# Inverse roots by a power operation on GpSimd in place of a root on ScalarE and a guard and reciprocal on VectorE

**Profiler page.** One profiled execution on the slowest core, in us unless ns is written; L12 is line 12 of the kernel. 1 busy time (PEld: TensorE's weight loads), 2 busy tenths in 40 slices (PEclk: granted clock), 3 DMA queues, 4 the chain that ended last, 5 costly groups with the idle time before them and its releaser, 6 DMA issues. The chain is left out here.

```text
span 1654.7 us, 25053 instructions; the slowest of 8 cores (1605.1 to 1654.7 us)
## 1 busy us (share of the span) xinstructions
PE 1314.3 (79%) x8628; PEld 811.6 (49%) x8628; DVE 867.0 (52%) x1912; ACT 792.3 (48%) x1454; POOL 248.0 (15%) x140
## 2 busy tenths in 40 slices
PE   4796869984979888898889989988945487968864
PEld 1784744442546455373553643734722244635843
DVE  4432434434844673956839538566324595434342
ACT  3212331123857664855748448456423485714342
POOL 1310000000013430703307006033000000001010
PEclk8775768876979898998998778987755698958795
DMA  2000035002000020020200200202016620400000
GB/s 53 11 1 1 1 98 165 1 2 75 2 1 1 1 81 1 0 80 0 80 0 0 80 0 0 80 0 80 0 38 196 190 85 2 157 1 1 1 1 2
DMA packets 42364, 64.79 MB, mean 39 GB/s; under 512 B 7239, under 2 KB 33729, under 8 KB 40849
## 3 DMA queue, kind: packets, MB, share of 16 engines
q1 hardware_dynamic: 41057, 63.36, 12.4%
q10 hardware_dynamic: 1232, 0.50, 0.1%
HBM read 52.78 MB, written 11.08 MB: 39 GB/s over the span
## 5 line engine op out<-in xcount | busy, mean ns | idle before, releaser
L1899 POOL TENSOR_TENSOR cosed<-cosed,sined 128x1024 f32<-128x1024 f32 (+1 forms) x48 | 106.7, 2223 | 408.0 <-DVE sined L1869 408.0
L1471 PE MATMUL ps<-work,prob 128*128 128x128 f32 (+1 forms) x768 | 123.5, 287 | 17.6 <-ACT prob L1509 10.1
L1471 PEld LDWEIGHTS ps<-work,prob 128*128 128x128 f32 (+1 forms) x768 | 97.4, 150 | 59.1 <-ACT prob L1509 36.7
L1739 PE MATMUL ps<-Wqkv,shifted 128*128 128x512 f32 x192 | 111.4, 716 | 18.9 <-PEq L145 18.1
L1810 ACT COPY values<-ps 64x512 f32<-64x512 f32 x192 | 111.4, 580 | 11.4 <-PE ps L1748 9.5
L1748 PE MATMUL ps<-Wqkv,shifted 128*64 128x512 f32 x384 | 111.3, 683 | 3.1 <-ACT values L1810 3.1
L1535 DVE TENSOR_REDUCE top<-ps 128x1 f32<-128x512 f32 (+1 forms) x128 | 72.7, 580 | 62.8 <-PE ps L1462 62.8
L1509 ACT ACTIVATE prob<-ps,top 128x154 f32<-128x154 f32 (+1 forms) x192 | 83.7, 495 | 22.0 <-DVE top L1535 21.5
L1462 PE MATMUL ps<-keys,queries 72*128 72x512 bf16 x128 | 53.2, 426 | 44.7 <-DMA keys<-keys_parts 26.6
L1436 ACT COPY turned<-ps 128x512 f32<-128x512 f32 (+1 forms) x128 | 73.8, 578 | 22.3 <-PE ps L1471 21.8
L1754 PEld LDWEIGHTS ps<-work,cosed 128*128 128x128 f32 x384 | 48.1, 157 | 70.0 <-issue 28.0
(11 more groups left out here) (519 smaller groups left out, 2871.7 us busy)
## 6 DMA issues: line engine op xcount, KB each, us to landing
Wqkv<-in_L_ffn_Wqkv SPq DMA_DIRECT2D x7, 1536.0 KB, 9.1
relative<-rows SPq DMA_DIRECT2D x32, 288.0 KB, 4.9
window<-relative SPq DMA_DIRECT2D x16, 512.0 KB, 6.9
table<-in_c_xpos SPq DMA_DIRECT2D x7, 512.0 KB, 7.2
Wo<-in_L_ffn_Wo SPq DMA_DIRECT2D x6, 512.0 KB, 4.9
gate<-in_L_ffn_gate SPq DMA_DIRECT2D x9, 256.0 KB, 6.7
up<-in_L_ffn_up SPq DMA_DIRECT2D x9, 256.0 KB, 7.2
down<-in_L_ffn_down SPq DMA_DIRECT2D x9, 256.0 KB, 7.7
```

The source lines that it names most:

```text
L1471: mm = nc.tensor.transpose(turned_at(i)[:, g, k, :], prob[:, i % PR, g, a:a + m], core.const["ident"])
L1739: mm = nc.tensor.matmul(made(kind)[:, BLK * half:BLK * half + BLK], xs[:, WIN + P * t:WIN + P * t + P], Wqkv[:, INNER * kind + BLK * half: ...
L1899: nc.gpsimd.tensor_tensor(cosed[:, s % 4, 0:width], cosed[:, s % 4, 0:width], sined[:, 0:width], ALU.add).then_inc(added, 1)
```

**Starting point.**

| what | us or share |
|---|---|
| median of three runs (lowest, highest) | 1606.86 (1606.26, 1608.65) |
| span of the profiled execution, slowest of 8 cores | 1654.7 |
| TensorE busy | 1314.3 (79%) |
| VectorE busy | 867.0 (52%) |
| ScalarE busy | 792.3 (48%) |
| GpSimd busy | 248.0 (15%) |
| root of the lengths, ScalarE, 48 times | 10.4 |
| ScalarE table loads at the helper that brings a table, 28 times | 35.9 |

**Reference program.**

```python
def _layernorm(x, axis=-1, eps=1e-05):
    m = jnp.mean(x, axis=axis, keepdims=True)
    v = jnp.var(x, axis=axis, keepdims=True)
    return (x - m) / jnp.sqrt(v + eps)
...
# layer 0, attention (2 heads of 64)
kkh = kkh / jnp.maximum(jnp.linalg.norm(kkh, axis=-1, keepdims=True), 1e-12)
y = ((yh - mu) / jnp.sqrt(var + EPS)).reshape(Bv, Tv, Cv) * ln_w + ln_b
...
# layer 0, cross attention
def rmsnorm(x, gamma):
    n = jnp.linalg.norm(x, axis=-1, keepdims=True) * x.shape[-1] ** (-0.5)
    return x / jnp.maximum(n, RMS_EPS) * gamma
...
# layer 1, feed-forward: six blocks of local attention (16 heads of 64, 512 tokens) and a gated product
def l2norm(t):
    return t / jnp.maximum(jnp.linalg.norm(t, axis=-1, keepdims=True), 1e-12)
q = l2norm(q) * qs
k = l2norm(k) * ksc
q = q * cos * scale + rotate_half(q) * sin * scale
k = k * cos * inv + rotate_half(k) * sin * inv
...
xn = (x - mu) / jnp.sqrt(var + 1e-05) * g + bln
```

**Change tried.** Wherever a root, a guard against small values and a reciprocal were taken, the guard now comes first, on the square, and one GpSimd instruction raises the result to the power -0.5 in place. The guard is on VectorE, but on GpSimd in `local_projections`. The tables that ScalarE brings for the root are no longer brought, and the one at the end of a pass is now that of the exponential. The division by the head width in `head_norms` moves into the scale of the square. The last feed-forward part keeps ScalarE's root.

```diff
-    c["cols"] = np.broadcast_to(np.array([LN_EPS, 6.4e-4, 1.0, 0.0]), (P, 4))
+    c["cols"] = np.broadcast_to(np.array([LN_EPS, 6.4e-4, 1.0, -0.5]), (P, 4))
...
+def inverse_root(core, a):
+
+    power = core.const["cols"][0:a.shape[0], 3:4]
+    if len(a.shape) == 3:
+        power = power.unsqueeze(2)
+    return core.nc.gpsimd.tensor_tensor(a, a, power.broadcast_to(list(a.shape)), ALU.pow)
+
+
...
         @block.scalar
         def _(act):
-            core.bring_table(ACT.Sqrt)
             for k in range(len(blocks)):
                 act.wait_ge(centred, k + 1)
                 nc.scalar.activation(own(square, k), bank(k, 0), ACT.Square, bias=0.0 if bias is None else bias).then_inc(squared, 1)
@@ -429,8 +435,6 @@
                     nc.scalar.activation(own(hold, k), bank(k, 0), ACT.Copy, scale=gain).then_inc(held, 1)
                 else:
                     nc.scalar.activation(own(hold, k), bank(k, 0), ACT.Identity, bias=0.0 if bias is None else bias).then_inc(held, 1)
-                act.wait_ge(var_done, k + 1)
-                nc.scalar.activation(by_tile(std[:, k], k), by_tile(bank(k, 1), k), ACT.Sqrt, bias=eps[0:step]).then_inc(rooted, 1)
             if then:
                 core.bring_table(then)
...
 
+        @block.gpsimd
+        def _(pool):
+            for k in range(len(blocks)):
+                pool.wait_ge(guard_done, k + 1)
+                inverse_root(core, by_tile(std[:, k], k)).then_inc(inverted, 1)
+            pool.wait_ge(inverted, len(blocks))
+
         @block.vector
         def _(dve):
             for k in range(len(blocks)):
-                dve.wait_ge(rooted, k + 1)
-                nc.vector.reciprocal(by_tile(std[:, k], k), by_tile(std[:, k], k)).then_inc(inverted, 1)
+                dve.wait_ge(var_done, k + 1)
+                nc.vector.tensor_scalar(by_tile(std[:, k], k), by_tile(bank(k, 1), k), LN_EPS, None, ALU.add).then_inc(guard_done, 1)
             for k in range(len(blocks)):
                 dve.wait_ge(held, k + 1)
                 dve.wait_ge(spread, k + 1)
...
@@ -720,11 +731,10 @@
                 link(nc.vector.tensor_tensor(c3, c3, mids[:].unsqueeze(2).broadcast_to([P, TILES, P]), ALU.subtract))
                 link(nc.vector.tensor_copy(ends[:].unsqueeze(2), c3[:, :, P - 1:P]))
                 nc.vector.tensor_tensor(dec[:], cum[:], dec[:], ALU.subtract).then_inc(decay_ready, 1)
-
-
-                dve.wait_ge(rooted, 1)
-                link(nc.vector.tensor_scalar(norm, norm, 1e-12, None, ALU.max))
-                nc.vector.reciprocal(norm, norm).then_inc(norms_inverted, 1)
+                dve.wait_ge(norms_done, 1)
+                nc.vector.tensor_scalar(norm, core.bank(0)[:, 0:2 * TILES].rearrange("p (t h) -> p t h", h=2), 1e-24, None, ALU.max).then_inc(guard_done, 1)
+
+
 
 
                 link(nc.vector.tensor_scalar(keff, xa[:], 1.0, vec[:, 4:5], ALU.subtract, ALU.mult))
@@ -746,8 +756,9 @@
             @block.gpsimd
             def _(pool):
 
+                pool.wait_ge(guard_done, 1)
+                inverse_root(core, norm).then_inc(norms_inverted, 1)
                 link = chained(pool, v_mixed)
-
                 link(nc.gpsimd.tensor_tensor(alpha[:], v[:], v[:], ALU.subtract))
                 link(nc.gpsimd.tensor_tensor(alpha[:], alpha[:], xv[:], ALU.mult))
                 link(nc.gpsimd.tensor_tensor(v[:], v[:], alpha[:], ALU.add))
...
             @block.scalar
             def _(act):
-                act.wait_ge(norms_done, 1)
-                nc.scalar.activation(norm, core.bank(0)[:, 0:2 * TILES].rearrange("p (t h) -> p t h", h=2), ACT.Sqrt).then_inc(rooted, 1)
                 act.wait_ge(decay_ready, 1)
...
                     .then_inc(bonus_ready, 1)
+                pool.wait_ge(var_ready, 1)
+                inverse_root(core, var).then_inc(inverted, 1)
+                pool.wait_ge(inverted, 1)
...
-                nc.vector.tensor_scalar(var[:], var[:], 1.0 / D64, None, ALU.mult).then_inc(var_ready, 1)
-                dve.wait_ge(rooted, 1)
-                link(nc.vector.reciprocal(var[:], var[:]))
+                nc.vector.tensor_scalar(var[:], var[:], 1.0 / D64, 6.4e-4, ALU.mult, ALU.add).then_inc(var_ready, 1)
+                dve.wait_ge(inverted, 1)
                 link(nc.vector.tensor_tensor(y3, y3, per(var), ALU.mult))
...
-            @block.scalar
-            def _(act):
-                act.wait_ge(var_ready, 1)
-                nc.scalar.activation(var[:], var[:], ACT.Sqrt, bias=core.const["cols"][:, 1:2]).then_inc(rooted, 1)
...
@@ -1044,19 +1049,21 @@
         @block.scalar
         def _(act):
             for k, (i, lo, hi) in enumerate(pieces):
-                nc.scalar.activation(square[:, k, 0:hi - lo], jobs[i][0][:, lo:hi], ACT.Square).then_inc(squared, 1)
+                nc.scalar.activation(square[:, k, 0:hi - lo], jobs[i][0][:, lo:hi], ACT.Square, scale=scale).then_inc(squared, 1)
+
+        @block.gpsimd
+        def _(pool):
             for k in range(len(pieces)):
-                act.wait_ge(summed, k + 1)
-                nc.scalar.activation(part(k), core.bank(2 * k)[0:step[k], 0:2 * tiles[k]].rearrange("p (t h) -> p t h", h=2), ACT.Sqrt, scale=scale) \
-                    .then_inc(rooted, 1)
+                pool.wait_ge(guard_done, k + 1)
+                inverse_root(core, part(k)).then_inc(inverted, 1)
+            pool.wait_ge(inverted, len(pieces))
 
         @block.vector
         def _(dve):
             for k in range(len(pieces)):
-                dve.wait_ge(rooted, k + 1)
-                nc.vector.tensor_scalar(part(k), part(k), floor, None, ALU.max).then_inc(floored, 1)
-                dve.wait_ge(floored, k + 1)
-                nc.vector.reciprocal(part(k), part(k)).then_inc(inverted, 1)
+                dve.wait_ge(summed, k + 1)
+                nc.vector.tensor_scalar(part(k), core.bank(2 * k)[0:step[k], 0:2 * tiles[k]].rearrange("p (t h) -> p t h", h=2), floor * floor, None, ALU.max) \
+                    .then_inc(guard_done, 1)
...
                     spread(act, nc.scalar.copy, copied_a, i)
-            core.bring_table(ACT.Sqrt)
             act.wait_ge(values_done, kt * H16 // QUAD)
             nc.scalar.copy(summed[:, 0, :], sum_bank(0)).then_inc(summed_a, 1)
...
-            def root(s):
-                act.wait_ge(summed, s + 1)
-                nc.scalar.activation(lengths[:, s % 2, s // 2, :], lengths[:, s % 2, s // 2, :], ACT.Sqrt).then_inc(rooted, 1)
-
...
             for t in range(TILES):
-                root(2 * t)
                 if t + 1 < TILES:
                     make_square(t + 1, 0)
                 copy_values(PER_TILE * t + 2)
-                root(2 * t + 1)
...
-            def invert(s):
-                dve.wait_ge(rooted, s + 1)
-                one = lengths[:, s % 2, s // 2, :]
-                nc.vector.tensor_scalar(one, one, 1e-12, None, ALU.max).then_inc(floored, 1)
-                dve.wait_ge(floored, s + 1)
-                nc.vector.reciprocal(one, one).then_inc(inverted, 1)
-
...
                 nc.vector.reduce_sum(lengths[:, kind, t, :], by_head(square[:, kind, :]), AX).then_inc(summed, 1)
-                if s >= 1:
-                    invert(s - 1)
-                    if s == STEPS - 1:
-                        scale_queries(dve, nc.vector, t, last_queries)
+                if s == STEPS - 1:
+                    scale_queries(dve, nc.vector, t, last_queries)
...
             keys = by_head(cosed[:, last % 4, :])[:, H16 // 2:]
             nc.vector.tensor_tensor(keys, keys, by_head(sined)[:, H16 // 2:], ALU.add).then_inc(last_added, 1)
-            invert(last)
             dve.wait_ge(last_added, 1)
             dve.wait_ge(inverted, STEPS)
...
+            guarded = chained(pool, guard_done)
             for s in range(STEPS):
                 pool.wait_ge(rotated, s + 1)
                 width = INNER // 2 if s == STEPS - 1 else INNER
                 nc.gpsimd.tensor_tensor(cosed[:, s % 4, 0:width], cosed[:, s % 4, 0:width], sined[:, 0:width], ALU.add).then_inc(added, 1)
+                one = lengths[:, s % 2, s // 2, :]
+                pool.wait_ge(summed, s + 1)
+                guarded(nc.gpsimd.tensor_scalar(one, one, 1e-24, None, ALU.max))
+                inverse_root(core, one).then_inc(inverted, 1)
                 if s >= 2 and s % 2 == 0:
                     scale_keys(s // 2 - 1)
...
                             nc.scalar.activation(gelu[0:m, j % 2, :], core.bank(2 * j + 1)[0:m], ACT.Gelu, bias=vec[0:m, 6 + j:7 + j]).then_inc(gelu_done, 1)
 
-                        core.bring_table(ACT.Sqrt)
+                        core.bring_table(ACT.Exp)
```

More of the change, by code:

```diff
@@ L381, in normalise @@
     nc = core.nc
-    eps = core.const["cols"][:, 0:1]
     with ExitStack() as mem:
@@ L388, in normalise @@
         std = core.buffer(mem, [step, len(blocks), 4], "std")
-        block, centred, squared, var_done, rooted, inverted, spread, held, gained, normed = \
```

(18 more changed lines are left out.)

**Effect.** The edit cost 7.4% of the run time.

The changed kernel takes 1727.95 us (median of four runs, 1724.68 to 1826.98) against 1607.76 us before (also a median of four): a ratio of 1.074, 95% interval 1.0714 to 1.0767, which is 115 to 123 us more, 119 in the middle. Runs in which one die was held at a lower clock are left out of every ratio here, and ratios are to runs of the kernel before on the same chip.

What follows compares the result with a forecast made beforehand. The prediction took VectorE to pace the projection loop before and GpSimd after; +11 us in 48 steps, -6 us at pass ends and +5 us in normalisations came to +10 us, 1617 us, range 1590 to 1665.

Steps and rivals of the forecast that it cites:

- the price of the power: Projection loop, GpSimd: the 16-column power has no row and was estimated at 0.6 us, a few times the ordinary operation.
- guard: Projection loop: the 16-column guard moved to GpSimd was to cost about 0.21 us a step.
- add and scale: Projection loop: GpSimd was to carry the add, 2.36 us, and the scale, 1.90 us, in each step.
- gaps: Projection loop: 0.2 us of gaps was counted in GpSimd's step.
- the forecast's own sum: Projection loop: 2.36 + 1.90 + 0.21 + 0.6 + 0.2 = 5.27 us a step, 0.23 us more, +11 us in 48 steps.
- The ends of the passes: End of each of six projection passes: the inverses were to come sooner, by an estimated 1 us, -6 us in all.
- the bottleneck moves from VectorE to GpSimd: Projection loop: GpSimd was to pace the step in VectorE's place, with nearly all of VectorE's 1.69 us gain lost.
- The normalisations: Roughly 19 normalisations: an add and a power replace root, reciprocal and handover, +0.3 us each, +5 us.
- The table loads: ScalarE: the loads removed stand beside waits, so nothing was counted for them.
- The way to the other side: Projection loop: a power no dearer than an ordinary 0.21 us operation gives a 4.88 us step and 1593 us.

**Why the prediction missed the size and had the place.**

The forecast was +10 us, from 1607 to 1617 us. The measured change is +119 us, and about 112 us of it are gone when the projections alone get their old root, guard and reciprocal back (1616.95 us, ratio 1.0041).

- **The cause.** A power of 16 columns by 128 rows takes 2.92 us on GpSimd, and it stands 48 times in a queue that was already busy for 4.26 of 5.03 us. The step becomes 2.35 + 0.25 + 2.92 + 1.90 = 7.42 us, by the timeline 7.40 us. With a product in the same place (0.21 us), which leaves the lengths without their inverse, the step is 4.70 us and the kernel takes 1612.1 us, no different from the kernel before (ratio 1.0004, 0.9966 to 1.0042). So it is what that instruction costs, not where it stands or that there is one more.
- **What failed: the price of the power.** The forecast took it as 0.6 us, about three times an ordinary operation of 16 columns. It is 2.92 us: 159 ns a column on about 0.38 us, some 70 times as much a column as the add. Every other term of the step was near: guard 0.25 us (0.21 forecast), add and scale 2.35 and 1.90 us as before, gaps under 0.1 us (0.2 forecast).
- **That the right price gives nearly the right total is in part luck.** With 2.92 us in the forecast's own sum the step would have been 7.59 us and the total 10 + 48 x 2.32 = 121 us, close to the measured 119. But a pass has seven distances from add to add and not eight, and the first of them grew only from 3.76 to 5.65 us, so that all of them together grew by 97 us (from 203.7 us with the old projections put back to 300.6 us) and not by 122. The ends of the passes, forecast 6 us shorter, are 7 us longer by the same two profiles. The two errors, 25 us too many and 13 us too few, have opposite signs and partly hide each other.
- **What held: the bottleneck moves from VectorE to GpSimd.** VectorE did lose the guard and reciprocal, and its busy time in a pass of the stage fell from 41.67 to 35.07 us. It spends the time waiting for GpSimd's add, 83.8 us in all. The forecast that nearly all of VectorE's gain is lost to the fuller GpSimd was right, and came out stronger: all of it is.
- **VectorE and GpSimd in each other's way.** Before the change the guard on VectorE took 1.44 us while GpSimd added, and ended with that add; where GpSimd was idle it took 0.17 us. So VectorE paced the old step in part by waiting: 2.37 us of add, then 2.67 us of VectorE's reciprocal and products make the 5.04 us. The Trainium skill, "SBUF — State Buffer", section "Who interferes with whom", says that a VectorE operation of this kind, when it runs in a two-port mode, and GpSimd lock each other out. The trace agrees with the lock-out; no run here shows the mode. After the change the two meet in another form at the end of a pass: VectorE scales the last queries in 2.92 us where it took 1.22 us before with GpSimd idle, and GpSimd's half-width add takes 2.24 us instead of 1.27. The Trainium skill, "SBUF — State Buffer", section "Who interferes with whom", also says that a VectorE operation with two inputs in SBUF contends with a GpSimd operation that reads there. The trace agrees: each of these operations has two inputs in SBUF, and both were stretched.
- **The end of a pass.** The forecast took 1 us a pass off, as the inverses would come sooner. They come later: VectorE waits 3.22 us there for the last power, and from the last add to the attention it is 10.40 us after and 9.55 us before in the pass shown above, 0.85 us more.
- **The normalisations.** The forecast for them was +5 us; everything outside the projections measured +7 us (ratio 1.0041, 1.0009 to 1.0074). One in the feed-forward part has 0.47 us more from guard to spread, with the power at 0.70 us (0.5 forecast).
- **The table loads.** The forecast counted nothing for the loads removed from ScalarE. There are 51 on core 5 before and 21 after, of 1.28 us each. No run changes them alone, so their price stays open. One sign that it is small: with the projections put back there is one load more inside each pass than before the change, and at the same clock of 0.96 a pass took 46.04 to 46.23 us, against 46.01 to 46.30 us before.
- **The way to the other side.** A power no dearer than a product was forecast at 1593 us. With a product in every place, and so without the inverse roots, the kernel takes 1587 to 1589 us in two runs: without its price the rearrangement is worth about 20 us, so the price of the power over a product is about 140 us in all.

The end of a pass of the projections, VectorE and GpSimd, in the timeline of the changed kernel:

```profile
709.56 1.90 POOL L1884 TENSOR_TENSOR cosed<-cosed,lengths 128x1024 f32<-128x1024 f32 x1
709.62 2.92 DVE L1736 TENSOR_TENSOR cosed<-cosed,lengths 128x1024 f32<-128x1024 f32 x1 [0.81 <-POOL lengths L234]
711.42 2.24 POOL L1890 TENSOR_TENSOR cosed<-cosed,sined 128x512 f32<-128x512 f32 x1
...
714.41 2.92 POOL L234 TENSOR_TENSOR lengths<-lengths,work 128x16 f32<-128x16 f32 x1
...
717.43 0.69 DVE L1873 TENSOR_TENSOR cosed<-cosed,lengths 128x512 f32<-128x512 f32 x1 [3.22 <-POOL lengths L234]
```

VectorE's scaling (second row) starts 0.06 us behind a scaling on GpSimd that takes its usual 1.90 us, and ends 1.08 us behind it. GpSimd's half-width add (third row) overlaps the rest of it. The second and third rows are the two stretched operations. The last row has VectorE's 3.22 us wait for the last power.

**What to carry to other kernels.**

An operation without a row has no price: bound it by what the kernel can bear. Here GpSimd had 0.77 us of idle time a step, so with a guard of 0.25 us any power over some 0.5 us made the step longer, and the step grows one for one with it: 2.70 us between a product of 0.21 us and a power of 2.92 us. Ask for each operation moved to GpSimd whether it is plain arithmetic or a function: the one function measured here, the power, cost some 70 times as much a column as the add. Root, guard and reciprocal on two engines, 0.22, 1.43 and 0.25 us with the guard's share mostly a wait for GpSimd, were together cheaper (1.90 us) than one power.

**What the runs showed of the hardware.**

- The power on GpSimd: 0.55 us for 1 column, 0.70 for 2, 1.70 for 8, 2.92 for 16, all with 128 rows. The ordinary product of 16 columns takes 0.21 us. The Trainium skill, "GPSIMD Engine Reference", section "Performance versus the Vector engine", gives 4497 ns for an fp32 add of 2048 columns, by my estimate from it 2.2 ns a column. The trace agrees: the add here, 2.36 us for 1024, is 2.3 ns a column.
- Some narrow operations are cheap on GpSimd: a guard of 16 columns took 0.25 us there in most steps (0.69 us at the end of a pass, beside VectorE), where on VectorE it took 1.43 us while GpSimd was adding and 0.17 us while GpSimd was idle.
